# Five steps later: combination, normalisation and gathers of the second graph layer

### What is the reference?

```python
x = x + ffn0(layernorm(x))            # top-2 experts: y = sum over e of w_e * y_e
xn = layernorm(layernorm(x)) * gamma + beta
neighbor = xn - s_out * (adj @ (s_in * xn))
x = x + softplus(xn @ W_self + neighbor @ W_neigh)
x = x + ffn1(layernorm(x))            # weights picked by route_id, one route per 128 rows
```

### What was edited?

`front_tile` reads the front work (combination, statistics, rstd, normalisation, scaling, transposes) of graphs 0 and 1 at the old lag and that of graphs 2 to 7 at a lag five steps longer. The gathers of all tiles get a lag of 5 in place of 0; they are only in GpSimd's program. The two counts that keep the shared PSUM bank 7 in order follow.

```diff
+        AHEAD, LATE = 2, 5
+        LAG_GATHER = 5
...
+        def late(g):
+            return LATE if g >= AHEAD else 0
+
+        def front_tile(tile, lag):
+            t = tile(lag)
+            if t and t.g < AHEAD:
+                return t
+            t = tile(lag + LATE)
+            return t if t and t.g >= AHEAD else None
...
-            return len([g for g in range(B) for h in range(2) if TURN + g * TB + 6 + h < step])
+            return len([g for g in range(B) for h in range(2) if TURN + late(g) + g * TB + 6 + h < step])
...
-                if (t := tile(FRONT)) and t.s % TB == 3:          # GpSimd, rstd
+                if (t := front_tile(tile, FRONT)) and t.s % TB == 3:
...
-                if t := tile(0):                                  # GpSimd, gathers
+                if t := tile(LAG_GATHER):
...
-            if t := tile(FRONT):                                  # VectorE
+            if t := front_tile(tile, FRONT):
...
-            if (t := tile(TURN + 1)) and t.n % TB >= 6:           # ScalarE
+            if (t := front_tile(tile, TURN + 1)) and t.n % TB >= 6:
...
-            if (t := tile(FRONT)) and t.n % TB == 6:              # ScalarE
+            if (t := front_tile(tile, FRONT)) and t.n % TB == 6:
...
-            if (t := tile(TURN)) and t.n % TB >= 6:               # TensorE
+            if (t := front_tile(tile, TURN)) and t.n % TB >= 6:
...
-                at_least(pe, d_zt, d_transposes_until(t.n + TURN))
+                at_least(pe, d_zt, d_transposes_until(t.n + TURN + late(t.g)))
```

### What did one profiled run look like?

How to read it: one execution, slowest core, us unless ns; L and a number is a source line. 1 busy time by engine, 2 the same in 40 slices (tenths; PEclk the granted TensorE clock), 3 DMA queues, 4 the chain that set the end, 5 groups by cost and what they waited for, 6 DMA issues and landing times.

```text
span 894.8 us, 22490 instructions
## 1 busy us (share of the span) xinstructions
PE 795.7 (89%) x6665; PEld 651.1 (73%) x6665; DVE 636.8 (71%) x2253; ACT 559.2 (63%) x1232; POOL 502.1 (56%) x697
## 2 busy tenths in 40 slices
PE   2989988999789997888998876799999999999987
PEld 2878877888778885655766653478877887887986
DVE  5668887888888776785778994677768675454663
ACT  0747766776567785655766732467676767666674
POOL 2424887888678766594057777777676322111220
PEclk8989999999999999999999997999999999999999
DMA  9722525052428215687888859766877776534453
GB/s 374 295 71 120 209 105 214 28 215 79 165 66 279 83 36 162 205 261 231 243 233 240 252 173 333 274 201 217 264 258 258 237 240 213 170 113 119 131 174 121
DMA packets 107322, 171.40 MB, mean 192 GB/s; under 512 B 10788, under 2 KB 73828, under 8 KB 105668
## 3 DMA queue, kind: packets, MB, share of 16 engines
q1 hardware_dynamic: 99012, 153.18, 51.1%
q0 software_dynamic: 8192, 16.79, 6.1%
HBM read 134.51 MB, written 29.39 MB: 183 GB/s over the span
## 4 chain that ended last, share of the span: by engine, by line
PE 55%; DVE 14%; POOL 13%; issue 9%; DMA 3%; SPq 3%; ACT 2%; DVEq 1%; ACTq 0%; POOLq 0%
PE ps L1275 11%; PE ps L1173 10%; PE ps L1570 6%; PE ps L795 4%; POOL expert_rows L537 4%; POOL work L1000 4%; PE ps L811 3%; PE ps L1592 3%; PE ps L1265 3%; PE ps L1288 3%; PE ps L1580 2%; DMA adjT<-expert_rows 2%; PE ps L1586 2%; PE ps L783 1%; POOL work L1488 1%
## 5 line engine op out<-in xcount | busy, mean ns | idle before, releaser
L1000 POOL DMA_INDIRECT work<-expert_out,work x128 | 140.3, 1096 | 41.6 <-issue 35.2
L537 POOL DMA_INDIRECT expert_rows<-work x128 | 134.7, 1053 | 44.6 <-issue 28.9
L1570 PE MATMUL ps<-work,adjT 128*128 128x129 f32 x1024 | 131.9, 282 | 9.3 <-DVE work L1373 9.3
L1173 PE MATMUL ps<-adjT,work 128*128 128x512 f32 x256 | 126.5, 619 | 13.6 <-DVE work L1041 13.6
L1275 PE MATMUL ps<-tables,espace 128*128 128x128 f32 x1024 | 132.8, 276 | 3.6 <-ACT tables L1256 2.1
L1570 PEld LDWEIGHTS ps<-work,adjT 128*128 128x128 f32 x1024 | 122.8, 196 | 9.3 <-issue 9.3
L1275 PEld LDWEIGHTS ps<-tables,espace 128*128 128x128 f32 x1024 | 124.3, 192 | 4.5 <-issue 2.7
L1238 POOL TENSOR_SCALAR work<-work 128x1 f32<-128x1 f32 x64 | 16.9, 264 | 150.6 <-DVE espace L1229 92.8
L823 ACT ACTIVATE adjT<-ps,eb 128x512 f32<-128x512 f32 x92 | 58.2, 684 | 56.7 <-PE ps L795 49.1
L1256 ACT ACTIVATE tables<-ps,btab 128x128 f32<-128x128 f32 x256 | 79.4, 366 | 21.7 <-issue 13.2
L1221 DVE TENSOR_TENSOR espace<-espace,ws 128x512 f32<-128x512 f32 x128 | 81.9, 680 | 10.0 <-DMA espace<-in_wr 10.0
(11 more groups left out here) (192 smaller groups left out, 1768.1 us busy)
## 6 DMA issues: line engine op xcount, KB each, us to landing
adjT<-in_adjT SPq DMA_DIRECT2D x65, 512.0 KB, 5.1
espace<-in_wr SPq DMA_DIRECT2D x64, 512.0 KB, 4.3
adjT<-in_adjT SPq DMA_DIRECT2D x7, 4096.0 KB, 14.1
adjT<-expert_rows SPq DMA_DIRECT2D x46, 256.0 KB, 3.2
expert_out<-work SPq DMA_DIRECT2D x46, 256.0 KB, 3.5
work<-espace SPq DMA_DIRECT2D x46, 128.0 KB
expert_rows<-work SPq DMA_DIRECT2D x18, 256.0 KB, 3.3
espace<-s_out_rows SPq DMA_DIRECT2D x8, 512.0 KB, 5.3
```

The lines of the kernel that those rows point to most:

```text
L537: G.indirect_dma_start(xs_rows, bass.IndirectOffsetOnAxis(slot[:, ring, k, i:i + 1], 0), zhl[:, ring, i, :], None).then_inc(r_scat[phase(t ...
L1000: G.indirect_dma_start(yg[:, par, i, k, :], None, y_rows[q], bass.IndirectOffsetOnAxis(places[:, par, i, k:k + 1], 0)).then_inc(c_gath[par ...
L1173: mm = M.matmul(agg, xsC[:, par, m], adjT[:, slot_of(t.g), h * HALF:(h + 1) * HALF, m * P:(m + 1) * P], start=(m == 0), stop=(m == TB - 1))
L1570: mm = M.matmul(ps[:, t.s % 2, 0:D + 1], adjT[:, p, i, m * P:(m + 1) * P], xn[:, p * TB + m, :], start=(m == 0), stop=(m == TB - 1))
```

### How long did it take before?

| | |
|---|---|
| median of 3 runs | 899.76 us (899.19 to 900.97) |
| the profiled execution's own time | 896.65 us |
| its span in the trace | 894.8 us |
| TensorE busy (PE) | 795.7 us, 89% |
| VectorE busy (DVE) | 636.8 us, 71% |
| GpSimd busy (POOL) | 502.1 us, 56% |
| 128 gathers at L1000 | 140.3 us, mean 1096 ns |

### What was predicted before the run?

TensorE was taken as the limit from about 582 us, with GpSimd pacing step 42's start. 2.3 - 1.2, about 1 us, plus up to 1 us from the moved wait, gave 898.4 us, range 895.2 to 901.2.

### Faster or slower?

The edit saved 0.58% of the run time.

The kernel after took 894.19 us in the median of six runs (893.21 to 896.1), the kernel before 899.13 us on the same chip (896.74 to 900.97). The ratio is 0.9942, with a 95% interval of 0.9918 to 0.9965: 5.2 us faster, 3.1 to 7.4 us. Timed once more, in another set of runs, the change took 893.66 us beside 899.67 us, ratio 0.9933 (0.9907 to 0.9959). The first profiled execution of after took 893.21 us and has a span of 891.3 us.

What follows compares the result with a forecast made beforehand.

Steps and rivals of the forecast that it cites:

- GpSimd has the same 32 gathers to make between graph 1's rstd and the last layer's first rstd, so the gate stays: GpSimd before the last layer: tiles 18 to 33 replace tiles 23 to 38, again 32 gathers, so the first rstd stays at 572 us.
- Removing VectorE's stop for graph 2's rstd gives nothing: VectorE at step 33: its stop and TensorE's 8.94 us wait go, but the same gate is only reached earlier; counted as nothing.
- Step 42 comes 2.3 us earlier, since graph 3's rstd leaves the gate, and VectorE saves nothing: Behind the gate: graph 3's rstd leaves the last layer's first two rstds, about 2.3 us sooner; combination replaces normalisation on VectorE.
- Graph 2's transposes cost 1.2 us in the full stretch: TensorE's full stretch: graph 2's two sets of transposes, 0.60 us each, now fall there and cost 1.2 us.
- The half clock makes the time longer, if anything: TensorE, idle some 10 us ahead of 573 us, starts the last layer at half clock: 3 us more, 902.8 us; slower 0.15.
- The waits of the later graphs are not on the path: Later graphs, in the last layer: their waits get shorter but are not on the path, so no gain was counted.
- Nothing ahead of 524 us was counted: The change was taken to act from 480 to about 582 us; graph 1's rstd waits for VectorE's statistics at 524.45 us.
- the moved wait: Added to the sum of about 1 us: the moved wait may give up to 1 us more.

### Why was the prediction wrong?

Every engine runs the same numbered steps. The last layer begins at step 39 with an rstd on GpSimd, the reciprocal root of the variance, for its first tile; this and the next one are the gate through which TensorE gets to its full stretch, which begins with the four aggregation matmuls of step 42. Times below count from GpSimd's rstd of graph 1 in the second graph layer (524.45 us in the first trace of the kernel before), unless a stretch is named.

The main cause of the gain, as far as the traces locate it, is that this full stretch starts earlier and at full clock. Before, step 42 stood behind graph 3's rstd on GpSimd and ran at half clock (3.75 us for its four matmuls, granted clock 0.50). After, neither is so (1.96 us, granted clock 1.00). Step 43 comes 4.0 us earlier (58.9 us against 62.9, means of two traces each). About 1.9 us are paid back at once, and near the end of the last layer, at step 104, 2.65 us are left (351.45 against 354.1). The measured gain is 5.2 us, so a good part of it stays open.

Point by point:

- **GpSimd has the same 32 gathers to make between graph 1's rstd and the last layer's first rstd, so the gate stays: right.** It took 47.8 and 47.9 us before, 47.5 us in both traces after.
- **Removing VectorE's stop for graph 2's rstd gives nothing: right.** TensorE's wait of 8.94 us went, and one of 11.49 us came at the gate.
- **Step 42 comes 2.3 us earlier, since graph 3's rstd leaves the gate, and VectorE saves nothing: right.** It started at 55.3 us against 57.6, which is 2.3 us. 2.0 of them come from graph 3's rstd: from the last layer's first rstd to step 42 it is 9.8 us in both traces of before, 10.2 us with the gathers alone made later, and 7.8 us in all four traces in which graph 3's rstd comes later. The other 0.3 us are the first rstd itself. The combination that took the place of graph 3's normalisation lasts 2.31 us against 2.19.
- **Graph 2's transposes cost 1.2 us in the full stretch: too small.** From step 43 to step 45 it took 10.02 us against 8.11, which is 1.9 us. The forecast counted 0.60 us for each of the two sets. A set in fact sets the work behind it back by 0.44 us (584.81 to 585.25 us), and the rest is lost at the last layer's transpose that follows each set. It comes 0.61 and 0.32 us later than before, counted from the matmuls ahead of it, since it waits for ScalarE's copies out of the shared bank (0.46 and 0.16 us in the rows). With graph 2 alone put back to its old steps the two steps took 8.12 us again.
- **The half clock makes the time longer, if anything: this step failed, and by its sign.** The prediction saw the long idle time that would come ahead of 573 us and named half clock as the way to a slower kernel, 3 us more. It had not looked at which clock step 42 ran at already. The row that it read was cut off at three matmuls in 2.90 us; the whole row says four in 3.75 us, twice the 1.88 us of step 41. In the kernel before, TensorE waited 2.72 and 2.32 us just ahead of step 42, and the clock was low when the full stretch began. In the kernel after it waits 11.49 us, runs step 41 at half clock (3.62 us, granted clock 0.50) where TensorE is not the limit, and is at full clock in step 42. That is worth 1.7 us (from step 42 to step 43 3.58 us against 5.26, the mean of 5.55 and 4.96). With extra matmuls in the two waits of the kernel before, this piece took 3.50 us, so it is the clock and no other wait. The Trainium skill, "TensorE: Matmul & The Clock Gate", Part 1, says that the clock follows how busy the array has been lately and knows two levels, 1.2 and 2.4 GHz. By that page the trace agrees: 3.75 and 1.88 us are one to two.
- **The waits of the later graphs are not on the path: nothing clear speaks against it.** From step 45 to step 104 the change took 282.5 us against 283.1. Most of these 0.5 us arise between the last layer's transposes of steps 95 and 96 (3.75 and 3.70 us against 4.24 and 4.22), where TensorE waits for ScalarE (0.62 us against 1.10). They can't be put down to the change: the kernel before with the extra matmuls, whose order there is that of before, took 2.90 us there, and the change with graph 2 put back 4.25 us.
- **Nothing ahead of 524 us was counted: incomplete.** In the old order graph 0's rstd stands behind the gathers through tile 14. In the second trace of before it came at 498.43 us, and VectorE waited for it in the middle of the experts:

```profile
501.21 2.25 DVE L1094 SCALAR_TENSOR_TENSOR work<-work,lng 128x128 f32<-128x128 f32 x8 [1.33 <-POOL work L986]
```

That row is from the timeline of all engines of the second trace of before; the trace with the extra matmuls has the same wait, and the first trace of before has none. After, that rstd stands behind the gathers through tile 9 and itself waits 8.20 us for VectorE's statistics (492.69 us); in none of the five traces with later gathers does VectorE wait for it. From the first combination of graph 0 to graph 1's rstd it took 45.24, 46.75 and 46.70 us in the three traces with the old order on GpSimd, and 45.17 to 45.75 us in the four with the gathers five steps later (45.22 us with the gathers two steps later). That is 0.8 us on average, and 1.3 us in the executions where the wait shows; the first trace of before is as fast there as the change, so this term rests on two traces. The Trainium skill, "PSUM — Partial Sum Buffer", section "Engine vs sequencer instructions", states that GpSimd's queue is strict first in, first out. The trace agrees: the rstd of 2.6 us starts only when the gathers ahead of it are issued.

The sum is -2.3 (earlier start) -1.7 (clock) +1.9 (transposes) -0.8 (graph 0's rstd), or -2.9 us, and -3.4 us with the 0.5 us behind step 45, which are not shown to be the change's. The prediction had -2.3, +1.2 and at most -1 for the moved wait, and no gain from the clock. It gave 898.4 us with a low end of 895.2, and 894.19 was measured. With the located terms it would have given 896.4 to 896.9 us, so the term that failed is less than the whole miss. Some 2 us of the measured 5.2 us stay unlocated: the two intervals begin at 3.1 and 3.7 us. Ahead of graph 1's rstd, traces with the same instructions reach it at 524.45, 525.73 and 528.85 us. The last 15 us of the program took 14.3 to 16.2 us, and to the very end the traces show a gain of only 1.9 us (367.7 and 367.2 us against 370.4 and 368.4). So single traces can't show where the rest comes from.

Both halves of the change are needed. The front work alone, with the gathers only two steps later, took 897.78 us, since GpSimd then waits 2.89 and 4.72 us for buffers in the last layer. The gathers alone took 901.33 us, since graph 2's combination then waits 6.84 and 5.28 us for gathers that have not been made. With graph 2 left early it took 897.41 us, for the same reason (7.16 and 5.02 us). These waits are in the traces; that they make up the whole of each difference is not shown.

### What carries over to other kernels?

Where one engine serves both the end of one stage and the start of the next in strict order, find the single instruction that opens the full stretch, and count only what stands between it and its fixed anchor. Here waits in front of that gate were free, and work moved behind it was paid with its hand-overs, not only its busy time. Look at the clock of the first matmuls behind the gate before counting on it: here an idle time followed by some uncritical work was cheaper than two short waits right ahead of the full stretch. A consumer and the gathers that feed it have to be moved together.

### What did the runs show of the hardware?

Two waits of 2.72 and 2.32 us, with 0.47 us of work between, were followed by four matmuls at half clock (3.75 us, granted clock 0.50; all else equal 1.88 us), and a wait of 11.49 us by about 5 us at half clock; in both cases TensorE was back at full clock by the next step. In the second trace of before nearly the same two waits (2.73 and 2.46 us) gave 3.34 us and a granted clock of 0.56, so the drop falls a little differently from one execution to the next. One wait alone did it too: with the gathers alone made later, a wait of 2.86 us was followed by four matmuls in 3.65 us (granted clock 0.51). Behind graph 1's rstd the two traces of the change stay within 0.4 us of each other at every step from 41 to 104, and those of the kernel before within 0.5 us.
